# A two-layer masked attention kernel: first masks in three transfers, new orders within layer 0, between the layers and at the end

## The edit

- The masks of the first block come in three transfers of two key tiles each, with a semaphore each, and each conversion waits for its own. SyncE waits for pack_b and the second of them before it issues pack_c and x_tok.
- In each step of layer 0 TensorE runs score0(s+1) ahead of sums(s-1).
- BO is folded at step 5 instead of 4. The scaling of the weights of Q1 leaves; the scale is applied as Q1 is read from PSUM.
- The residual of block 0 moves from step 10 to between the clips of step 11, block 0's second statistics from 14 to 13, the first layer 1 masks from 13 to behind layer 0, two deviations on ScalarE ahead of the sums' logarithm.
- T1.0 moves behind mix0(14). O0.2 and O0.3 move ahead of half_scores, V1.0 behind it, in other banks. VectorE's order between the layers is new.
- Layer 1's first units are turned and scored in another order; inversions and their transposes come a pair earlier; the last two units, output projections and normalisations are reordered.

The diff, without the lines around it:

```diff
      ("V0.1", 7, "act"), ("Q0.1", 6, "dve"), ("BO", 6, "dve")]
-    + [("O0.0", 6, "dve"), ("O0.1", 6, "dve"), ("T1.0", 6, "act"), ("K1.0", 6, "act"), ("Q1.0", 6, "dve")]
-    + [("V1.0", 7, "dve"), ("T1.1", 6, "act"), ("O0.2", 7, "dve"), ("O0.3", 6, "dve"), ("T1.2", 7, "act"), ("K1.1", 5, "act"),
-       ("V1.1", 4, "dve"), ("T1.3", 6, "act"), ("K1.2", 7, "act"), ("V1.2", 6, "dve"), ("Q1.1", 4, "act")]
+    + [("O0.0", 6, "dve"), ("O0.1", 6, "dve"), ("T1.0", 6, "act"), ("O0.2", 0, "dve"), ("K1.0", 1, "act"), ("Q1.0", 2, "dve")]
+    + [("O0.3", 7, "dve"), ("T1.1", 6, "act"), ("V1.0", 5, "dve"), ("T1.2", 6, "act"), ("K1.1", 5, "act"),
+       ("V1.1", 4, "dve"), ("T1.3", 6, "act"), ("K1.2", 7, "act"), ("V1.2", 6, "dve"), ("Q1.1", 7, "act")]
...
     slots = []
-    for p in range(1, PAIRS + 1):
-        for u in (2 * p - 2, 2 * p - 1):
-            slots += [(f"T{u}.{c}", "dve" if u % 2 else "act") for c in range(2)]
+
+    def turns(u):
+        engine = "dve" if u % 2 or u == 0 else "act"
+        if u == 1:
+            engine = "act"
+        slots.extend([(f"T{u}.0", "act" if u == UNITS - 1 else engine), (f"T{u}.1", engine)])
+
+    for u in range(4):
+        turns(u)
+    for p in range(3, PAIRS):
+        turns(2 * p - 2)
+        turns(2 * p - 1)
...
-            if p == 2 * end + 2:
+            if p == 2 * end + 1:
...
                 slots.append((f"O{g}", "dve"))
+    turns(UNITS - 2)
+    slots.append(("O2", "dve"))
+    turns(UNITS - 1)
...
         first_adj_loaded = sem("first_adj_loaded")
-        adj_t_loaded = [sem(f"adj_t_loaded{b}") for b in range(len(BLOCKS))]
+        adj_t_loaded = {b: sem(f"adj_t_loaded{b}") for b in range(1, len(BLOCKS))}
+        first_block_loaded = [sem(f"first_block_loaded{i}") for i in range(3)]
...
             sp.dma_start(b_in[:, :], pack_b).then_inc(b_loaded, DMA)
+            sp.wait_ge(b_loaded, DMA)
+            sp.wait_ge(first_block_loaded[1], DMA)
...
                 taken_from("Q1.0")
+                taken_from("O0.2")
...
                 if part == 0:
-
-                    for u in (4 * qt + 2, 4 * qt + 3):
-                        name = f"T{u}.1"
+                    for name in (f"T{4 * qt + 2}.1", f"T{4 * qt + 3}.0"):
...
                         pe.wait_ge(l1_masked, UNITS)
+                else:
+                    pe.wait_ge(copied["dve"], copied_by(f"T{4 * qt + 3}.1"))
...
             for s in range(STEPS + 1):
+                if s + 1 < STEPS:
+                    score0(s + 1)
...
                     sums(s - 1)
-                if s + 1 < STEPS:
-                    score0(s + 1)
...
                     project_queries0(1)
-                if s == 4:
+                if s == 5:
...
                     project_out0(1)
+                if s:
+                    mix0(s - 1)
...
                     turn_x1(0)
-                if s == 16:
-                    pe.wait_ge(c_loaded, DMA)
-                    taken_from("T1.0")
-                    fill("K1.0")
-                    project1("K1.0")
-                if s:
-                    mix0(s - 1)
+            fill("O0.2")
+            pe.wait_ge(l0_clipped, 2 * STEPS)
+            project_out0(2)
+            pe.wait_ge(c_loaded, DMA)
+            taken_from("T1.0")
+            fill("K1.0")
+            project1("K1.0")
...
-            pe.wait_ge(q1_scaled, 2)
...
-            fill("V1.0")
+            fill("O0.3")
...
-            project1("V1.0")
+            project_out0(3)
...
             turn_x1(1)
-            fill("O0.2")
-            project_out0(2)
-            fill("O0.3")
-            project_out0(3)
+            fill("V1.0")
+            pe.wait_ge(l0_scaled, STEPS)
+            project1("V1.0")
...
             fill("K1.1")
-            pe.wait_ge(l0_scaled, STEPS)
...
             project1("Q1.1")
-            for p in range(1, PAIRS + 1):
-                if p == 1:
-                    turn(0)
-                    turn(1)
-                else:
-                    if p < PAIRS:
-                        score1(p)
-                    turn(2 * p - 2)
-                    turn(2 * p - 1)
+            turn(0)
+            score1(2)
+            turn(1)
+            turn(2)
+            turn(3)
+            for p in range(3, PAIRS):
+                score1(p)
+                turn(2 * p - 2)
+                turn(2 * p - 1)
...
-                    if p == 2 * end + 2:
+                    if p == 2 * end + 1:
...
                         project_out1(g)
-                if p >= 3:
-                    mix1((p - 3) // 2, (p - 3) % 2)
+                mix1((p - 3) // 2, (p - 3) % 2)
+            turn(UNITS - 2)
+            project_out1(2)
+            mix1(T - 2, 1)
+            turn(UNITS - 1)
...
                 dve.wait_ge(filled, filled_by(name))
-                dve.tensor_scalar(q1[0][:, t0 * P:t1 * P], bank_of(name)[:, 0:(t1 - t0) * P], b_col["Q1"], None, ALU.add)\
+                dve.wait_ge(q1_scaled, 1)
+                dve.tensor_scalar(q1[0][:, t0 * P:t1 * P], bank_of(name)[:, 0:(t1 - t0) * P], SCALE, b_col["Q1"], ALU.mult, ALU.add)\
...
             def make_clip_masks(part, at, cols):
-                dve.wait_ge(adj_t_loaded[part], DMA)
+                dve.wait_ge(adj_t_loaded[part] if part else first_block_loaded[at // (2 * HALF) - 1], DMA)
...
                     dve.wait_ge(l1_mixed, (u - TURNED) // HEADS + 1)
-                elif u == 1:
+                elif u == 0:
...
                     clip(2 * s)
+                    if s == 11:
+                        add_residual0(0)
...
                     take_queries0(1)
-                if s == 4:
+                if s == 5:
...
-                    dve.tensor_scalar(w_t["Q1"], w_t["Q1"], SCALE, None, ALU.mult).then_inc(q1_scaled, 1)
-                if s == 10:
-                    add_residual0(0)
...
                 if s == 13:
-                    make_bias_masks(0, 2)
+                    second_stats(0)
...
-                    second_stats(0)
...
                     first_stats(1)
-            affine(1)
-            take_queries1("Q1.0")
-            second_stats(1)
-            for h in range(HEADS):
-                half_mask_max(h)
-            normalise0(1)
-            take_values1("V1.0")
+                if s == 16:
+                    affine(1)
+                    second_stats(1)
...
             first_stats(2)
+            take_queries1("Q1.0")
+            normalise0(1)
...
+            first_stats(3)
+            make_bias_masks(0, 2)
...
-            first_stats(3)
+            affine(3)
...
-            affine(3)
+            second_stats(3)
+            half_mask_max(0)
...
-            second_stats(3)
...
+            take_values1("V1.0")
+            for h in range(1, HEADS):
+                half_mask_max(h)
...
-            take_values1("V1.2")
...
                 other_half_mask_max(h)
+            copy_turned(0, 0)
+            copy_turned(0, 1)
+            take_values1("V1.2")
+            mask_max(4)
+            mask_max(5)
...
-            for p in range(1, PAIRS + 1):
-                if 2 <= p < PAIRS:
-                    mask_max(2 * p)
-                    mask_max(2 * p + 1)
+            copy_turned(3, 0)
+            copy_turned(3, 1)
+            for p in range(3, PAIRS):
+                mask_max(2 * p)
+                mask_max(2 * p + 1)
...
                 for g, (_, end) in enumerate(GROUPS):
-                    if p == 2 * end + 1:
+                    if p == 2 * end:
...
                         group_stats(g)
+            add_residual1(2)
...
             norm_context(3)
+            copy_turned(UNITS - 1, 1)
+            group_stats(2)
...
+            norm_context(4)
...
-            norm_context(4)
-            normalise1(3)
...
             group_stats(4)
+            normalise1(3)
...
                     act.wait_ge(q1_scaled, 1)
-                act.activation(target, bank_of(name)[:, 0:(t1 - t0) * P], ACT.Identity, bias=bias).then_inc(taken["act"], 1)
+                act.activation(target, bank_of(name)[:, 0:(t1 - t0) * P], ACT.Identity, bias=bias,
+                               scale=SCALE if name[0] == "Q" else 1.0).then_inc(taken["act"], 1)
...
                     act.wait_ge(l1_mixed, (u - TURNED) // HEADS + 1)
-                elif u == 0:
+                elif u == 1:
...
                     exp0(2 * s)
+                if s in (12, 14):
+                    deviation(s // 2 - 6)
...
                     inverse_sums(s - 1)
-                if s == 12:
-                    deviation(0)
...
-                    deviation(1)
+                    deviation(2)
...
-            deviation(2)
...
+            deviation(4)
...
-            deviation(4)
...
             deviation(5)
+            deviation(7)
...
             take_projected("K1.1")
-            deviation(7)
...
             take_projected("K1.2")
+            for u in range(3):
+                exp1(u)
+            copy_turned(1, 0)
+            copy_turned(1, 1)
```

(29 more changed lines are left out.)

## The computation

```python
# layer 0, with q, k, v = x @ W.T + b, keys in 8 chunks of 128
scores = clip(q @ k_chunk.T / sqrt(32), -10, 10)
scores = where(mask == 0, -10, scores)
attn   = softmax(scores)                  # over the 128 keys of a chunk
ctx    = sum over the chunks of attn @ v_chunk
out    = layernorm(ctx @ Wo.T + bo + x) * gamma + beta
x      = layernorm(x + out)
# layer 1
scores = where(adj == 0, -inf, q @ k.T / sqrt(32))
attn   = nan_to_num(softmax(scores))      # over all 1024 keys
x      = layernorm(x + (attn @ v) @ wo.T + bo)
```

## Where the time went without the edit

| what | value |
|---|---|
| the profiled execution's own time | 194.53 us |
| its span, from first to last instruction | 192.7 us (cores: 190.0 to 192.7) |
| median of three runs | 194.40 us |
| TensorE matmul, busy | 154.1 us, 80% |
| VectorE, busy | 134.1 us, 70% |
| ScalarE, busy | 116.4 us, 60% |
| GpSimd, busy | 40.8 us, 21% |
| granted TensorE clock, mean of a core | 0.905 to 0.923 |

### Profiler output for the unedited kernel

How to read it: one execution, slowest core, us unless ns; L and a number is a source line. 1 busy time by engine, 2 the same in 40 slices (tenths; PEclk the granted TensorE clock), 3 DMA queues, 4 the chain that set the end, 5 groups by cost and what they waited for, 6 DMA issues and landing times. The chain is left out here.

```text
span 192.7 us, 4183 instructions; the slowest of 8 cores (190.0 to 192.7 us)
## 1 busy us (share of the span) xinstructions
PE 154.1 (80%) x1666; PEld 88.3 (46%) x1666; DVE 134.1 (70%) x260; ACT 116.4 (60%) x205; POOL 40.8 (21%) x48
## 2 busy tenths in 40 slices
PE   7864598989898685397475769899979997999771
PEld 2332121223353363243373326677656675776650
DVE  0340658999979999116734163989997987998743
ACT  2152565799996877432013248888876776698621
POOL 7200001628753782610000200000100030021030
PEclk9999669999999999669576576999999999999998
DMA  5999920069920000000100001000000010001001
GB/s 143 254 184 179 128 27 0 0 81 149 167 48 0 3 0 3 0 0 20 37 0 0 0 16 40 0 3 0 3 0 5 0 32 0 5 0 31 0 10 48
DMA packets 8131, 7.80 MB, mean 40 GB/s; under 512 B 2352, under 2 KB 6192, under 8 KB 8112
## 3 DMA queue, kind: packets, MB, share of 16 engines
q0 software_dynamic: 4944, 3.93, 15.4%
q1 hardware_dynamic: 3168, 3.61, 7.2%
HBM read 10.42 MB, written 0.52 MB: 57 GB/s over the span
## 5 line engine op out<-in xcount | busy, mean ns | idle before, releaser
L925 ACT ACTIVATE ring<-stage 128x1024 f32<-128x1024 f32 x32 | 33.7, 1052 | 17.0 <-DVE stage L687 17.0
L687 DVE SCALAR_TENSOR_TENSOR stage<-psum,clip_mask 128x1024 f32<-128x1024 f32 x32 | 37.6, 1215 | 2.4 <-PE psum L403 1.9
L774 DVE CUSTOM_DVE_ANT_0 stage<-psum,bias_mask 128x1024 f32<-128x1024 f32 x28 | 33.1, 1220 | 6.0 <-issue 3.1
L954 ACT ACTIVATE stage<-stage,row_max 128x1024 f32<-128x1024 f32 x32 | 36.4, 1146 | 0.0
L489 PEld LDWEIGHTS psum<-ident,stage 128*128 128x128 f32 x256 | 28.1, 143 | 15.2 <-ACT stage L954 8.2
L489 PE MATMUL psum<-ident,stage 128*128 128x128 f32 x256 | 33.1, 284 | 1.9 <-ACT stage L954 1.9
L403 PE MATMUL psum<-q,k 32*128 32x128 f32 (+2 forms) x256 | 19.5, 420 | 7.1 <-DVE stage L687 6.8
L964 ACT ACTIVATE ring<-psum 128x512 f32<-128x512 f32 x32 | 17.4, 595 | 12.9 <-PE psum L489 12.9
L1066 POOL TENSOR_TENSOR context_sum<-context_sum,scaled 128x512 f32<-128x512 f32 x11 | 14.6, 1324 | 41.5 <-DVE scaled L696 41.5
L786 DVE COPY ring<-psum 128x512 f32<-128x512 f32 x32 | 20.6, 684 | 3.2 <-PE psum L489 3.2
L430 PE MATMUL psum<-ring,v_tok 128*32 128x128 f32 (+2 forms) x256 | 18.9, 418 | 3.6 <-DVE scaled L696 3.6
(11 more groups left out here) (97 smaller groups left out, 172.4 us busy)
## 6 DMA issues: line engine op xcount, KB each, us to landing
bias_mask<-adj POOLq DMA_DIRECT2D x1, 2048.0 KB, 17.4
clip_mask<-adj_t POOLq DMA_DIRECT2D x1, 768.0 KB, 18.6
c_in<-pack_c SPq DMA_DIRECT2D x1, 640.0 KB, 10.8
adj_int<-adj_t SPq DMA_DIRECT2D x1, 512.0 KB, 6.2
x_tok<-x SPq DMA_DIRECT2D x1, 512.0 KB, 21.1
clip_mask<-adj_t POOLq DMA_DIRECT2D x1, 512.0 KB, 22.0
clip_mask<-adj_t POOLq DMA_DIRECT2D x2, 256.0 KB, 22.9
q_moved<-q SPq DMA_DIRECT2D x4, 128.0 KB, 2.3
```

What stands on the lines that cost most here:

```text
L687: dve.scalar_tensor_tensor(out=stage[:, u % STAGE, :].rearrange("p (h n) -> p h n", h=2), in0=pair_banks(u), scalar=0.5, in1=mask_of(s)[:, ...
L774: dve.tensor_tensor_reduce(out=stage[:, u % STAGE, :], in0=psum[:, 2 * (u % 2):2 * (u % 2) + 2, :].rearrange("p b n -> p (b n)"), in1=bias ...
L925: act.activation(ring[:, u % (2 * RING), :], stage[:, u % STAGE, :], ACT.Exp, scale=EXP_SCALE0).then_inc(l0_exped, 1)
L954: act.activation(stage[:, u % STAGE, :], stage[:, u % STAGE, :], ACT.Exp, bias=row_max[:, u:u + 1], scale=-1.0, accum_out=row_sum[:, u:u + ...
```

## Measured

New time over old: 0.886, so faster.

The changed kernel takes 172.7 us (median; the profiled execution 172.62, its span 170.8). The ratio to the kernel before (195.0 us, the median of its four runs) is 0.886, with a 95% interval of 0.879 to 0.892. A fourth run took 189.6 us, with four cores at a lower clock, and the ratio leaves it out. The forecast was 177 with a range of 170 to 186. The sign and the range held, and the gain between the two profiled executions was 21.9 us instead of 17.7. That is outside the 174 to 181 that the prediction had for its own mechanism, and inside its rival 4 (171 to 173), whose two conditions did not come about either: the fold stalled, and the clock fell between the layers.

What follows compares the result with a forecast made beforehand. TensorE bounds layer 1, layer 0's engines are nearly balanced, and weak places are the mask wait and between the layers. Gains 6.1 - 1.7 + 11.9 + 1.4 = 17.7 from 194.53 give 176.8, said as 177; range 170 to 186.

Steps and rivals of the forecast that it cites:

- rival 4: Fold and between layers: the fold's stall doesn't arise and the upper clock holds, 171 to 173 us; chance 0.10.
- Masks, 6.1: Start of layer 0: first third of the masks at about 12 us, step 2 clips at 17.6 instead of 23.65.
- The fixed cost of more transfers: Mask transfers: about 2.0 us fixed cost each; two more on the path would add 4.0, making 181.
- Rival 2: Start: the first third of the masks lands with the others at 18 to 19, giving 183 us; chance 0.09.
- Steps of layer 0, -1.7: Layer 0, steps 2 to 14: gains and losses of the new order and moves sum to -1.7 us.
- Nothing is lost: Layer 0 steps: scores ahead of sums delays the logarithm by about 1 us, uses up the slack, but costs no time.
- Rival 1: Layer 0: the new order closes a loop without slack; hand-overs lose 8 us, 185, or at worst 193; chance 0.17.
- Between the layers, 11.9: From step 15's clips to layer 1's first exponential: 28.0 us instead of 39.9, 11.9 gained.
- 1.0 for the clock: Between the layers: 1.0 us added to the sum for half clock in a part of the stretch.
- The 0.7 that the working takes for the moved layer 1 masks: Between the layers: half of the masks' 1.49 us, moved there from layer 0, taken as 0.7.
- The end, 1.4: End: invert(4) no longer waits 1.05 for GpSimd, group 3's normalisation leaves the last residual's way, 0.35; 1.4 gained.
- Rival 3: Layer 0: TensorE drops to its lower clock, 2.8 us lost a step, eight such steps give 199; chance 0.06.

Runs made afterwards that it cites:

- a_no_hold: The changed kernel without SyncE's wait ahead of pack_c and x_tok, the three mask transfers kept; 173.0 us.
- b_masks_only: The kernel before with only the three mask transfers and SyncE's wait added, every order as before; 187.8 us, against 195.8 beside it.
- a_sums_first: The changed kernel with the sums ahead of the next scores in every step of layer 0, as before the change; 169.1 us.
- a_half_first: The changed kernel with VectorE's half mask passes and their layer 1 masks back ahead of the normalisations between the layers; 176.2 us.
- a_t1_early: The changed kernel with T1.0 back ahead of mix0(14), as before the change; 172.0 us.
- a_end_undone: The changed kernel with VectorE's order at the end as before the change; 176.6 us.

## Review

### Why the prediction held where it did, step by step

- **Masks, 6.1.** Right in mechanism and place: the first third in time (11.37 for the 12 taken), TensorE's V0.1 late next. Step 2 came 6.8 earlier; 0.7 of this is only an earlier step 0, which varies from core to core, and 6.1 is the distance between the two steps. Of these 5.1 are the masks and 1.00 is score0(2) ahead of sums(0), which the prediction had counted in. That a third is harmless up to 14.7 was a little too generous: at 14.32 a score already waits 1.04 for it, which an early start hid (a_no_hold). Undone, the masks cost 8.2 and not 6.1: the late landing also takes TensorE's clock down in step 3, and this had no term.
- **The fixed cost of more transfers**, which would have made it 181, was not seen on the path. Three issues took GpSimd 2.32 us instead of 1.00 for one, 1.3 more for the 1.8 costed, and they were hidden.
- **Rival 2**, a first third that lands with the others at 18 to 19, did not come about: it was there by 11.4.
- **Steps of layer 0, -1.7**: -1.3 measured, and the terms that were written down came out one by one. Step 4 gained 1.3 for 1.4, step 5 lost 2.1 for 2.1, steps 6 to 9 gained 0.28 for 0.3, steps 10 and 11 lost 0.2 for 0.2, steps 12 to 14 lost 0.7 for 0.9. Step 2 is luck. It gained 0.1 where -0.2 was written, out of two terms that the prediction did not have: 1.7 gained by the full clock (b_masks_only) and 1.6 lost by the new order (a_sums_first).
- **"Nothing is lost" by the new order.** This step of the working was wrong. The order as a whole costs 3.6. I walked it link by link, and it held only in steps without a fill. The lateness of ScalarE was in my own working, at "about 1 us"; I did not carry it to the fills, where it costs 4.4 us in all. The forecast of the time did not suffer, since the waits at the fills were in its terms (1.72, 0.77 and 2.03 measured for about 1.8, 0.85 and 1.8), but booked as the price of moving the fold and the residuals, and not of the order.
- **Rival 1**, a loop with no slack, did not come about: steps 6 to 10 are 3.15 apart.
- **Between the layers, 11.9**: 15.1 measured, the mis-sized term and most of the 4.2 us by which the gain was missed. T1.2 came 16.0 behind step 15 instead of 17.8. TensorE was already 1.0 early when the mix of step 15 was done (6.5 for 7.5), among other things because T1.0 took 0.66 for the 1.08 of the half clock in the earlier trace rows; by the end of O0.3 it was 1.5 early, and VectorE's part took 4.9 for 5.2. From T1.2 to the exponential it was 8.7 instead of 9.2 plus 1.0 for the clock. I had added the half clock once to lengths taken from rows that were already at half clock. That VectorE's order sets T1.2 (a_half_first), and that the place of T1.0 did not take the wait of 4.64 away (a_t1_early), were as argued. The 0.7 that the working takes for the moved layer 1 masks stands in no term of the sum.
- **The end, 1.4**: 1.3 measured. The working behind it was thin: a_end_undone shows 3.9 at stake. Less the 1.3, the other moves at the end would by this estimate have cost some 2.6 alone, and VectorE's order gives it back with more.
- **Rival 3**, the slower clock in layer 0, did not come about (1.00 from 21.5 to 30). It was right that the clock decides, but the places are the gap ahead of T1.2 and the end.
- **Rival 4** has the measured time in its range, and not its mechanism: the fold stalled by 1.72, and on seven of eight cores the clock fell between the layers.

What stays open: the split of the 15.1 us by each single move between the layers. Only VectorE's half mask passes (3.5), T1.0's place (-0.3) and the clock (2.7 more to be had) were taken apart. Open, too, is why the clock falls on one core and not on another behind the same gap.

### What to carry to other kernels

Price a reorder of one engine by where it makes the others late, and follow this lateness to the next place where somebody waits for them: an order that gained 1.3 us at the start and in the steps without a fill lost 4.4 us in four others, and mixing it with the old one gave less than the old one alone. When the terms of a forecast come out, ask still which cause each wait belongs to. Compare distances between the same instructions before times: they told 0.3 us apart from a luckier start. In a stretch where engines wait in turn, look at the queue of the engine that all pass through, and put behind the chain what only the next stage needs. And cut a transfer where its first part is wanted; when it then lands earlier than it is needed, more bandwidth for it is worth nothing.

### What was not expected of the hardware

- TensorE's clock multiplied short gaps. Behind a gap of 2.20 us at the end it fell to 0.50 on five of eight cores, which cost them up to 1.7 us on top of the wait. Behind one of 2.58 us ahead of T1.2 it fell on seven of eight, for up to 2.7 us. Ten products of zeros in that gap, 2.32 us long and of no use otherwise, gave these back on all cores.
- The same gap in the same program does not always do it. The changed kernel's mean granted clock is 0.966 to 0.993 and its spans 167.5 to 170.8 us; with the zeros it is 0.993 to 0.997, and the spans lie within 167.4 to 168.4.
- The landing of one mask transfer varies by more than 2 us: the first conversion behind the single transfer began at 19.84, 20.66 and 22.11 us on the slowest cores of three kernels with that transfer.
